# Short bf16 products in TensorE's waits of the opening stages, in an adaptive-norm, scan and local-attention kernel

### What is the reference?

```python
x = L0_attn_x                                            # (32, 256, 128) float32
mod = (_silu(L0_c) @ L0_wmod).reshape(32, 6, 1, -1)
sa, ca, ga, sb, cb, gb = (mod[:, 0], ..., mod[:, 5])     # ga, gb: magnitude at least 0.25
h = _layernorm(x) * (1 + ca) + sa
x = x + ga * _L0_attn_ref(h, ...)    # part 1
h = _layernorm(x) * (1 + cb) + sb
x = x + gb * _L0_ffn_ref(h, ...)     # part 2
# part 1: x_in, z = tanh, sigmoid of x @ W_in.T; dt = sigmoid((x_in @ W_x.T)[..., :1] * W_dt + b_dt)
#         a = exp(-softplus(dt)); h_t = a * h_(t-1) + (1 - a) * x_in_t, scanned over the tokens
#         layernorm(h * z) * gamma + beta + x
# part 2, two layers: token shift; q, k, v = h @ wqkv (128 -> 3 x 512, 8 heads of 64)
#         q, k l2-normalised and rotated; softmax attention in windows of 64 with the window before
#         x += o @ wo; token shift, layernorm, h @ w1 + b1, a * gelu(g), x += h @ w2 + b2
```

### What was edited?

The 14 float32 idle products become 155 bf16 products of 256 columns, on a tile `still` that GpSimd fills at the start. Their number is set anew for each step. They stand ahead of 20 steps, up to `pT_mm11.0`. `mod_mm`, `gate_mm` and `b1_mm` also issue one such product, into columns 256 to 511 of the step's bank, ahead of each of their narrow products (4 columns, or 1): 18 in all. The order of the steps, the banks and the other waits are as before.

```diff
--- before.py
+++ after.py
@@ -54,12 +54,12 @@
 
 ORDER = {
     "tensor": """
-        mod_mm.0@0+6 b_T0.0@0+2 outer_mm.0@1 b_x.0@2 b_z.0@3 b_T0.1@4 b_dtmm.0@2 b_z.1@1 b_x.1@5 gate_mm.0@2
-        b_dtmm.1@5 b_T0.2@1 b_mean1.0@3 b_var1.0@5 b_z.2@2 b_x.2@0 b_mean2.0@3+1 b_var2.0@2+1 b_dtmm.2@0
-        b_mean1.1@4+1 b_T0.3@2 b1_mm.0@3 b_var1.1@0 q_proj0.0@5 q_proj1.0@3 b_mean1.2@0 b_mean2.1@1 b_x.3@7
-        b_var1.2@2 b_var2.1@5 b1_mm.1@2 v_proj1.0@5 b_dtmm.3@7 b_z.3@1 q_proj1.1@6+3 b_mean2.2@1 q_proj0.1@3
-        b_mean1.3@5 b_var2.2@2 b_var1.3@0 qT_mm1.0@0 v_proj0.0@2 kT_mm0.0@6 kT_mm1.0@0 qT_mm0.0@1 s_mm1.0@6
-        s_mm0.0@0 v_proj1.1@3 q_proj0.2@4 q_proj1.2@6 v_proj0.1@2 kT_mm0.1@4 b_mean2.3@5 pT_mm11.0@0 b_var2.3@2
+        mod_mm.0@0+26 b_T0.0@0+14 outer_mm.0@1 b_x.0@2 b_z.0@3 b_T0.1@4+4 b_dtmm.0@2+5 b_z.1@1 b_x.1@5 gate_mm.0@2
+        b_dtmm.1@5 b_T0.2@1 b_mean1.0@3 b_var1.0@5+12 b_z.2@2 b_x.2@0 b_mean2.0@3+9 b_var2.0@2+9 b_dtmm.2@0
+        b_mean1.1@4+10 b_T0.3@2 b1_mm.0@3+5 b_var1.1@0 q_proj0.0@5 q_proj1.0@3+4 b_mean1.2@0+2 b_mean2.1@1 b_x.3@7
+        b_var1.2@2 b_var2.1@5+4 b1_mm.1@2 v_proj1.0@5 b_dtmm.3@7 b_z.3@1 q_proj1.1@6+18 b_mean2.2@1 q_proj0.1@3
+        b_mean1.3@5 b_var2.2@2 b_var1.3@0 qT_mm1.0@0+6 v_proj0.0@2 kT_mm0.0@6 kT_mm1.0@0 qT_mm0.0@1+1 s_mm1.0@6+1
+        s_mm0.0@0+2 v_proj1.1@3 q_proj0.2@4 q_proj1.2@6+4 v_proj0.1@2 kT_mm0.1@4+17 b_mean2.3@5 pT_mm11.0@0+2 b_var2.3@2
         qT_mm0.1@1 kT_mm1.1@4 pT_mm10.0@0 s_mm0.1@1 qT_mm1.1@6 pT_mm00.0@5 pT_mm01.0@4 v_proj0.2@3 s_mm1.1@6
         q_proj0.3@4 oT_mm1.0@0 q_proj1.3@1 oT_mm0.0@0 pT_mm01.1@6 kT_mm1.2@7 wo_mm.0@0 pT_mm00.1@7 qT_mm1.2@6
         c_mean.0@3 kT_mm0.2@0 pT_mm11.1@1 pT_mm10.1@2 v_proj1.2@6 qT_mm0.2@1 oT_mm0.1@7 oT_mm1.1@2 s_mm1.2@0
@@ -157,7 +157,7 @@
 
 
 ONCE = (
-    "c_in vec_in row_in0 row_in1 row_in2 row_in3 qk_newton0 qk_newton1 x_in ident_in win_in wmod_in wgate_in tab_in late_in wq_in layer1_in v_mix0 v_mix1 out_stored"
+    "c_in vec_in row_in0 row_in1 row_in2 row_in3 qk_newton0 qk_newton1 x_in ident_in win_in wmod_in wgate_in tab_in late_in wq_in layer1_in v_mix0 v_mix1 out_stored still_set"
 ).split()
 
 
@@ -226,6 +226,7 @@
         rot = sb("rot", [128, DEPTH, TILES, 4, DH])
         qks = sb("qks", [128, DEPTH, 2, DH])
         biases = sb("biases", [128, 3])
+        still = sb("still", [128, L], BF16)
         vec = sb("vec", [128, N_VEC])
         b1f = sb("b1f", [128, DEPTH, 6])
         bdt_half = sb("bdt_half", [128, 1])
@@ -371,18 +372,25 @@
 
                 for owner, unit in before[name, u]:
                     pe.wait_ge(sig[FREED_BY[owner]], unit + 1)
+
                 if idle_products[name, u]:
-                    pe.wait_ge(sig["consts_set"], 1)
+                    pe.wait_ge(sig["still_set"], 1)
                 for _ in range(idle_products[name, u]):
-                    mm(ps[:, bank_of[name, u], 0:D], avg[:], avg[:], start=True, stop=True)
+                    mm(ps[:, bank_of[name, u], 0:L], still[:, 0:D], still[:], start=True, stop=True)
+
+            def between(name, u):
+
+                mm(ps[:, bank_of[name, u], L:2 * L], still[:, 0:D], still[:], start=True, stop=True)
 
 
             def mod_mm(u, name, vectors):
 
                 take_bank(name, 0)
                 pe.wait_ge(sig["silu_set"], 1)
+                pe.wait_ge(sig["still_set"], 1)
                 pe.wait_ge(sig["wmod_in" if name == "mod_mm" else "wgate_in"], 16)
                 for k, j in enumerate(vectors):
+                    between(name, 0)
                     last = mm(full(name, 0)[:, SEQS * k:SEQS * (k + 1)], wmods[:, D * j:D * (j + 1)], csilu[:],
                               start=True, stop=True)
                 last.then_inc(sig[name], 1)
@@ -575,9 +583,11 @@
 
                 take_bank("b1_mm", l)
                 pe.wait_ge(sig["vec_in"], 32)
+                pe.wait_ge(sig["still_set"], 1)
                 pe.wait_ge(sig["layer1_in" if l else "late_in"], 32 if l else 80)
                 for half in range(2):
                     for k, (lo, m) in enumerate(CHUNKS):
+                        between("b1_mm", l)
                         last = mm(ps[0:m, bank_of["b1_mm", l], 3 * half + k:3 * half + k + 1],
                                   w1s[:, l, half * HID + lo:half * HID + lo + m], vec[:, V_LN_B + l:V_LN_B + l + 1],
                                   start=True, stop=True)
@@ -1230,6 +1240,7 @@
         @block.gpsimd
         def _(pool):
             g = nc.gpsimd
+            g.memset(still[:], 0.0625).then_inc(sig["still_set"], 1)
 
 
             def wq_low(l):
```

### What does the profiler show before the change?

How to read it: one execution, slowest core, us unless ns; L and a number is a source line. 1 busy time by engine, 2 the same in 40 slices (tenths; PEclk the granted TensorE clock), 3 DMA queues, 4 the chain that set the end, 5 groups by cost and what they waited for, 6 DMA issues and landing times.

```text
span 211.2 us, 5525 instructions; the slowest of 8 cores (208.0 to 211.2 us)
## 1 busy us (share of the span) xinstructions
PE 192.6 (91%) x1890; PEld 149.9 (71%) x1890; DVE 178.6 (85%) x394; ACT 177.2 (84%) x513; POOL 96.8 (46%) x81
## 2 busy tenths in 40 slices
PE   6697989898868999999999996996999999999992
PEld 6475666676646877879878875765868977977681
DVE  1755778997999999999959999999989988574895
ACT  5366999987999998899897985999899899788950
POOL 0000151919678639378375066184988570401100
PEclk9999988759999999999999999999999999999999
DMA  4978230000020200202000000200200112000001
GB/s 96 233 202 293 69 133 2 0 0 0 5 47 0 56 3 2 51 2 48 9 0 2 3 0 0 53 2 0 53 3 2 29 28 50 3 0 3 18 33 50
DMA packets 4908, 8.36 MB, mean 40 GB/s; under 512 B 1041, under 2 KB 2706, under 8 KB 4882
## 3 DMA queue, kind: packets, MB, share of 16 engines
q1 hardware_dynamic: 4594, 7.76, 13.8%
q10 hardware_dynamic: 288, 0.26, 0.5%
HBM read 5.40 MB, written 0.52 MB: 28 GB/s over the span
## 4 chain that ended last, share of the span: by engine, by line
PE 70%; ACT 15%; DVE 6%; issue 4%; DMA 2%; DVEq 0%; SPq 0%; ACTq 0%
PE ps L545 7%; PE ps L510 7%; PE ps L469 5%; PE ps L501 5%; ACT prob L742 4%; PE ps L594 4%; PE ps L526 4%; PE ps L447 4%; PE ps L448 3%; PE ps L569 3%; PE ps L449 3%; PE ps L570 2%; PE ps L571 2%; PE ps L558 2%; DMA x_row<-in_x 2%
## 5 line engine op out<-in xcount | busy, mean ns | idle before, releaser
L742 ACT ACTIVATE prob<-ps,nmax 128x128 f32<-128x128 f32 x128 | 45.1, 406 | 2.1 <-DVE nmax L1068 2.1
L1271 POOL TENSOR_TENSOR qk_u<-qk_u,rn 128x512 f32<-128x512 f32 x28 | 29.6, 1080 | 16.5 <-DVE rn L1054 16.5
L1263 POOL TENSOR_TENSOR qk_u<-qk_u,qk_w 128x1024 f32<-128x1024 f32 x12 | 29.1, 2424 | 5.6 <-DVE qk_w L1106 5.6
L742 ACT ACTIVATION_READ_ACCUMULATOR prob<-ps,nmax 128x1 f32 x128 | 31.3, 247 | 0.0
L1275 POOL TENSOR_TENSOR prob<-prob,lrec 128x1024 f32<-128x1024 f32 x11 | 21.3, 1941 | 13.8 <-DVE lrec L1075 13.8
L1094 DVE TENSOR_TENSOR qk_u<-ps,rot 128x1024 f32<-128x1024 f32 x16 | 19.5, 1216 | 2.1 <-ACT qk_sq L688 1.9
L1068 DVE TENSOR_REDUCE nmax<-ps 128x8 f32<-128x1024 f32 x16 | 19.4, 1219 | 1.7 <-PE ps L501 1.6
L1106 DVE TENSOR_TENSOR qk_w<-ps,rot 128x512 f32<-128x512 f32 x32 | 20.4, 679 | 0.0
L469 PE MATMUL ps<-idf,qk_u 128*128 128x128 f32 x128 | 18.0, 276 | 2.3 <-DVE qk_w L1106 1.8
L1036 DVE TENSOR_REDUCE ss<-qk_sq 128x16 f32<-128x1024 f32 x16 | 19.3, 1208 | 0.0
L510 PE MATMUL ps<-idf,prob 128*128 128x128 f32 x128 | 18.1, 278 | 1.1 <-ACT prob L742 1.1
(11 more groups left out here) (154 smaller groups left out, 539.5 us busy)
## 6 DMA issues: line engine op xcount, KB each, us to landing
V<-V SPq DMA_DIRECT2D x16, 128.0 KB, 2.5
wq<-in_wqkv SPq DMA_DIRECT2D x2, 768.0 KB, 7.3
w1s<-in_w SPq DMA_DIRECT2D x2, 341.0 KB, 13.1
x_row<-in_x SPq DMA_DIRECT2D x4, 128.0 KB, 4.7
X<-in_xT SPq DMA_DIRECT2D x1, 512.0 KB, 7.2
wos<-in_wo SPq DMA_DIRECT2D x1, 512.0 KB, 10.8
outT<-X SPq DMA_DIRECT2D x4, 128.0 KB, 1.8
w2s<-in_w SPq DMA_DIRECT2D x1, 384.0 KB, 11.1
```

The source lines that it names most:

```text
L742: last = f(prob[:, t, h, :], ps[:, bank_of[f"s_mm{t}", u] + h // 4, o], ACT.Exp, bias=nmax[:, t, h:h + 1], accum_out=lsum[:, t, h:h + 1])
L1263: g.tensor_tensor(qk_u[:, u % 2, t, :], qk_u[:, u % 2, t, :], qk_w[:, t, :], ALU.add).then_inc(sig[f"rot{t}"], 1)
L1271: g.tensor_tensor(x, x, r, ALU.mult).then_inc(sig[f"{'qk'[which]}_unit{t}"], 1)
```

### How fast was the old version?

| | before |
|---|---|
| median of 3 runs | 212.41 us (211.79 to 212.46) |
| profiled execution | 213.35 us, span 211.2 us on its slowest core (2) |
| PE busy, share of the span | 192.6 us, 91% |
| DVE, ACT, POOL busy | 178.6, 177.2, 96.8 us |
| chain that ended last | PE 70%, ACT 15%, DVE 6%, issue 4%, DMA 2% |
| DMA | 4908 packets, 8.36 MB |

### What was expected?

PE was taken as the bound (70% of the chain of waits). Opening 2.7 us, then 1.2 and 0.8 us less 0.4 and up to 1 us, part kept by ScalarE and VectorE: 3.4 us in all, to 209.0 us (206.0 to 212.6).

### Faster or slower?

Run time went up by 0.73%.

The change makes the kernel slower by 0.7%: 214.19 us (213.64 to 214.54, 6 runs) against 212.44 us (211.79 to 213.10, 6 runs) in the same comparison, a ratio of 1.0073 with a 95% interval of 1.0049 to 1.0097.

What follows compares the result with a forecast made beforehand.

Steps and rivals of the forecast that it cites:

- The rise of the clock: Opening stage, where PE runs at half pace: denser products lift the clock by about 6 us, net gain 2.7 us.
- The share of the fillers that falls into waits: Opening up to 26.3 us: new fillers cost about 7.5 us, of which perhaps 2.5 us fall into waits.
- Less 0.4 us for 18 products in place of 6 instructions: Before 47 us: 18 bf16 products replace six float32 filler instructions (1.65 us at 42.84 us), costing 0.4 us.
- Up to 1 us for the 17 ahead of a transpose: 17 new bf16 products ahead of a transpose: up to 1 us taken off the gain.
- The half-clock stretch before 47 us, if gone: Granted clock 0.50 at 45.76 us: full pace gives 1.2 us on six fp32r products, some 0.8 us on other pieces.
- The price of one product: A 256-column bf16 product, estimated from fp32r rows: 0.12 us at full pace, 0.22 us at half.
- The strongest way to the other side: Float32 pairs and waits between stages keep the clock low; 0.22 us per product, about 216 us; slower by over 0.3%: 0.17.

### Why was the prediction wrong?

The prediction was 209.0 us (206.0 to 212.6), faster with a chance of 0.72. The kernel took 214.19 us, 0.7% more than before.

**Main cause.** The bf16 products (fillers) stand behind the wait for a PSUM bank and ahead of the wait for inputs. Where the bank's wait ends last, or nearly so, they fill no idle time; they delay a product that is ready. On the changed kernel's slowest core they are busy for 23.3 us while PE still idles for 8.3 us directly ahead of them. Of the 155, 40 stand ahead of the first two steps, 82 in the rest of the opening, up to 43 us, and 33 later. Taking out 43 of the 82 and all 33 late ones gives 209.78 us, a ratio of 0.9923 to the kernel before; with the late 33 back it is 211.60 us, a ratio of 1.0005. With the 82 kept and only the 33 out it is 213.71 us, a ratio of 1.0085. The 33 alone in the kernel before give 213.50 us, where that kernel took 211.86 us. So the higher clock is worth more than the fillers cost when half of the 82 are gone and none is late; the second half of the 82 eats that, and the 33 late ones would eat it by themselves. That the position behind the bank's wait is what makes them cost is read from the traces; no run moved them.

**The rise of the clock: right as a mechanism, mis-sized as a gain.** The prediction took the opening to run at half pace and to come up with denser work. It did: the granted clock of the cores went from 0.959 to 0.983 up to 0.991 to 0.999, and a pair of 256-column float32 products that took 0.85 us on the chain took 0.45 us. But the gain was worked out from the slowest core alone. It forecast 2.7 us by 26 us; on that core the first square of the projections came 2.1 us earlier (31.51 for 33.57 us), on core 3 it came 1.8 us later (31.86 for 30.03 us), and on the mean of the eight 0.1 us later (31.7 for 31.6 us). Core 3 of the kernel before had its clock up from about 13 us by its products' pace (pairs spaced 0.5 us from 14 us on), where core 2 had to wait until 26 us. The Trainium skill, in "TensorE: Matmul & The Clock Gate", Part 1, "What's actually happening", says that one kernel runs a different number of products at the low clock from run to run; the eight cores agree, as they left the low clock at different times with the same program.

**The share of the fillers that falls into waits was about right.** The prediction put 2.5 of 7.5 us of new opening work into waits. The 43 opening products that one run left out are about 4.7 us of PE work at 0.11 us each, and gave 2.1 us back on cores whose clock stays up, 2.6 us in the mean.

**The cost at the start was left out.** The prediction counted the 14 fillers ahead of the first transposes, but put nothing down for the 26 ahead of the first modulation product. They lasted 4.3 to 5.4 us from 1.1 us on, as the products were at half pace for part of them. On core 3, whose inputs come early, VectorE could copy the modulation at 6.78 us instead of 5.43 us, and 14 fillers of 1.70 us followed in place of 1.22 us of old ones. As a mean over the cores, the transposes of the first inputs began at 8.5 us instead of 7.3 us. On the seven cores of the changed kernel whose clock stays up to the end, the rest of the span behind these transposes is 202.5 to 202.7 us whether they begin at 7.8 or at 8.9 us, so this delay comes off the end in full: 1.2 us of the 1.7 us by which the mean spans of the two profiled executions differ. No run took these 40 fillers out, and the clock might come up later without them, so what they cost in all stays open.

**"Less 0.4 us for 18 products in place of 6 instructions".** This step failed on size. By the prediction's own price it was 0.5 us (18 at 0.12 us, less 1.65 us). On the slowest core PE waited 1.20 us, the clock fell 0.3 us into the fillers, and they took 3.75 us, against 1.65 us for the old ones; on the other seven they took 2.14 us at full pace. Nine in place of 18, with no other change to a kernel that lacks the late products, took 0.95 us off the span of a core whose clock stays up, and brought the ratio to the kernel before from 1.0085 to 0.9940.

**"Up to 1 us for the 17 ahead of a transpose".** They took 2.03 us, in a place where before the transposes had started straight after VectorE freed the bank (idle 1.8 us, ended by that). The bank was the last wait, which the trace of before already showed. On cores whose clock stays up, the 17 cost between 0.6 and 1.2 us in the end, 1.0 us by the time from the first transposes to the end. All 33 late products cost 1.69 us of mean span when added to the kernel before. The prediction had the 16 others down for nothing; taking them out as well took 0.7 to 1.0 us off such cores.

**"The half-clock stretch before 47 us, if gone".** In the profiled execution it went on seven of the eight cores and became shorter on the slowest one, where the windows still read 0.50 between 42 and 44 us. The forecast put a net gain of 1.6 us on this stretch; between the first and the fourth square the mean core gained 0.1 us, and the slowest one lost 1.4 us of its earlier lead of 2.1 us. This fall is not the cause of the loss: only two of the six executions had a core whose granted clock shows such a fall, and the other four took 213.64 to 214.22 us.

**The price of one product was right.** From a 512-column product 0.12 us were estimated at full pace; 17 of them moved what follows by 1.87 us, 0.11 us each. "TensorE: Matmul & The Clock Gate" of the Trainium skill, Part 2, "Back-to-back issue gap", gives columns over 2.4 GHz and 2.5 ns for the gap of one product by itself, which is an estimate of 0.109 us for 256 columns, and the trace agrees.

**The strongest way to the other side was named wrong.** It was that the clock stays low in spite of the fillers, for about 216 us. The kernel did turn out slower, with the clock up nearly throughout.

**What the runs undid in the later explanation.** After the result the late products looked like the whole loss, and taking them out was to give about 212.4 us. It gave 213.71 us, and 214.15 us with only the 17 out, because the opening loses too (by 0.7 us on cores whose clock stays up), and because on some cores the clock then fell at 62 to 68 us. Without the 17 such a core ended about 2.1 us later (212.04 against 209.97 us), and each execution had at least one. The cost of a fall was not the same everywhere: in the six kernels that had cores of both kinds the mean difference was between 0.5 and 2.6 us. What decides between two cores with the same waits is not settled by these runs.

### What carries over to other kernels?

Products that are only to hold TensorE's clock should run in the wait that ends last, which no run here tried. Behind a bank's wait and ahead of ready inputs each one of 256 columns delays the next step by its 0.11 us; of 43 such products (4.7 us) 2.1 to 2.6 us reached the end of the kernel. Look at the idle time just ahead of the filler's own group in the profile: if it is still there, the filler does not fill that wait, and halving it is the first thing to try (here 43 of 82 opening products fewer, with the late ones out, turned a ratio of 1.0085 into 0.9923). Look at the very start too: a delay ahead of the first transposes came off the end in full on every core that stayed up (the rest of the span was 202.5 to 202.7 us on seven cores). Read the gain of a clock over all cores, and judge a removal by the mean span as well as by the slowest core, as one fall of the clock on one core of eight can hide what all the others gained (here 212.04 us on a core where it fell, 209.97 us on the others).

### What did the runs show of the hardware that was not expected?

- In the kernel before the cores have different clock histories (at full pace from about 13 us on core 3, from about 26 us on core 2): within one execution, spans lay between 208.0 and 211.2 us with one program and no traffic between the cores. With the clock up almost throughout, as with half the opening's fillers, 77 of 80 spans had a mean of 207.17 us, and the other three ended 2.5 us later.
- The granted clock read 1.00 in the windows of the first 26 us of core 2 in both kernels, although the products were at half pace up to about 26 us in one and only up to about 4 us in the other. The spacing of equal products tells it there; that column doesn't.
- In the kernel without the 17 late products, after the same two waits (1.55 and 0.61 us on one core, 1.53 and 0.63 us on another) one core fell to 0.50 of the clock and the other did not, within one execution.
